# Four buffers of split context instead of three, with contexts 2 to 4 loaded and 2 and 3 split ahead of the attention loop

## What was changed

`c16` gets a fourth buffer. Room for it comes from moving four small tiles of the front part into a region that is used again later, and from a narrower tile of zeros that is read by a broadcast. Contexts 2, 3 and 4 are loaded, and 2 and 3 split, ahead of the loop; inside it, context b + 3 is loaded in steps 3 to 5 of batch b = 2, 3, 4, and context b + 2 is split once the weighted sums of batch b - 2 are done. The split of a context and the spreading of a mask become two functions, and a mask is loaded in step 6 of its batch's second predecessor. The last part of context 1 is transposed in step 4 instead of 6, through bank 7.

```diff
--- before.py
+++ after.py
@@ -128,7 +128,7 @@
 def context_at_step(n):
 
     c, j = n // QT + 1, n % QT
-    at = {4: (0, 6), 5: (1, 6), 6: (2, 6)} if c % 2 == 0 else {2: (0, 7), 3: (1, 7), 6: (2, 6)}
+    at = {4: (0, 6), 5: (1, 6), 6: (2, 6)} if c % 2 == 0 else {2: (0, 7), 3: (1, 7), 4 if c == 1 else 6: (2, 7 if c == 1 else 6)}
     return (c, *at[j]) if c < B and j in at else None
 
 
@@ -211,6 +211,10 @@
         xT = cut([CC, 2, NT * P], F16, 2)
         wp_in = cut([CC, C], F32, 4)
         wpT = cut([CC, C], F32, 4)
+        bproj = cut([C], F32, 4)
+        headmask = cut([HC, VW], F32, 4)
+        den = cut([2 * NT, LH], F32, 4)
+        slots_i = cut([CAP], I32, 4)
         cut = carver(rc)
         Qt = cut([2, B, NQ], F16, 2)
         cut = carver(rc)
@@ -223,19 +227,16 @@
         mb = cut([2, SK], BF16, 2)
         m_in = cut([SK], U8, 1)
 
-        c16 = sb("c16", [P, 3, 2, KT, D], F16)
+        c16 = sb("c16", [P, 4, 2, KT, D], F16)
         W2 = sb("W2", [P, 2, QH, C], F16)
         oT = sb("oT", [P, 2, QH, P], F16)
         x_sb = sb("x_sb", [P, NT, C], F32)
         x1 = sb("x1", [P, NT, C], F32)
-        bproj = sb("bproj", [P, C], F32)
         ident = sb("ident", [P, P], F32)
         ident16 = sb("ident16", [P, P], F16)
         ones16 = sb("ones16", [P, P], F16)
         before = sb("before", [P, P], F16)
-        zero16 = sb("zero16", [P, NT * P], F16)
-        headmask = sb("headmask", [P, HC, VW], F32)
-        slots_i = sb("slots_i", [P, CAP], I32)
+        zero16 = sb("zero16", [P, P], F16)
         slots = sb("slots", [P, CAP], F16)
         in_batch = sb("in_batch", [P, 2], F32)
         valid = sb("valid", [P, 1], F32)
@@ -245,7 +246,6 @@
         rr = sb("rr", [P, 3], F32)
         flag = sb("flag", [P, 2], F32)
         warm = sb("warm", [P, 6], F32)
-        den = sb("den", [P, 2 * NT, LH], F32)
         st = sb("st", [P, NT, 6], F32)
         mv = sb("mv", [P, NT, 2], F32)
         ve = sb("ve", [P, NT], F32)
@@ -405,6 +405,12 @@
             for part in range(3):
                 load_context(1, part)
             load_mask(1)
+            for part in range(3):
+                load_context(2, part)
+            load_mask(2)
+            for b in (3, 4):
+                for part in range(3):
+                    load_context(b, part)
 
             for n in range(TILES + 2):
                 b, j = divmod(n, QT)
@@ -412,10 +418,10 @@
                     transpose_low(n - 2)
                 if 1 <= n <= TILES:
                     transpose_high(n - 1)
-                if b + 2 < B and 3 <= j < 6:
-                    load_context(b + 2, j - 3)
-                    if j == 5:
-                        load_mask(b + 2)
+                if 5 <= b + 3 < B and 3 <= j < 6:
+                    load_context(b + 3, j - 3)
+                if 3 <= b + 2 < B and j == 6:
+                    load_mask(b + 2)
 
             def load_experts(g):
                 e = slice(GE * g, GE * (g + 1))
@@ -486,14 +492,17 @@
             nc.gpsimd.affine_select(out=headmask[:], in_=headmask[:], compare_op=ALU.is_ge, fill=0.0, base=HD - 1,
                                     pattern=[[HD, HC], [0, VW]], channel_multiplier=-1).then_inc(consts_set, 1)
 
-            def split_ctx(b):
+            def split_context(b):
 
                 pool.wait_ge(ctx_dma, 64 * (b + 1))
-                if b >= 3:
-                    pool.wait_ge(pv_done, 2 * b - 4)
-                nc.gpsimd.tensor_copy(c16[:, b % 3, 0], c_in).then_inc(ctx_high, 1)
+                if b >= 4:
+                    pool.wait_ge(pv_done, 2 * b - 6)
+                nc.gpsimd.tensor_copy(c16[:, b % 4, 0], c_in).then_inc(ctx_high, 1)
                 pool.wait_ge(ctx_high, b + 1)
-                nc.gpsimd.tensor_tensor(c16[:, b % 3, 1], c_in, c16[:, b % 3, 0], ALU.subtract).then_inc(ctx_split, 1)
+                nc.gpsimd.tensor_tensor(c16[:, b % 4, 1], c_in, c16[:, b % 4, 0], ALU.subtract).then_inc(ctx_split, 1)
+
+            def spread_mask(b):
+
                 pool.wait_ge(mask_dma, 16 * (b + 1))
                 if b >= 2:
                     pool.wait_ge(masked, QT * (b - 1))
@@ -503,13 +512,18 @@
             pool.wait_ge(filled, front.at("xT", CC - 1) + 1)
             pool.wait_ge(bproj_dma, 16)
             nc.gpsimd.tensor_tensor(x_sb[:], x_sb[:], bproj[:].unsqueeze(1).to_broadcast([P, NT, C]), ALU.add).then_inc(x_biased, 1)
-            split_ctx(0)
-            split_ctx(1)
+            for b in range(2):
+                split_context(b)
+                spread_mask(b)
+            for b in (2, 3):
+                split_context(b)
             pool.wait_ge(scored, 1)
             nc.gpsimd.memset(PH[:, :, SK:SKP], 0.0).then_inc(p_pad, 1)
             nc.gpsimd.memset(PL[:, :, SK:SKP], 0.0).then_inc(p_pad, 1)
             for b in range(2, B):
-                split_ctx(b)
+                spread_mask(b)
+                if b + 2 < B:
+                    split_context(b + 2)
 
             pool.wait_ge(masked, TILES)
             for m, v in ((gs[:, :, G:G + KG], -2 * BIG), (t8, -2 * BIG), (t6, -2 * BIG), (r3[:, :, E:E + 2], -2 * BIG)):
@@ -538,10 +552,12 @@
 
         @block.tensor
         def _(pe):
+            zeros = zero16[:].unsqueeze(1).to_broadcast([P, NT, P])
+
             def stay_warm(bank, n):
 
                 for k in range(n):
-                    nc.tensor.matmul(ps[:, bank, :], zero16[:, 0:P], zero16[:], start=True, stop=True)
+                    nc.tensor.matmul(ps[:, bank, :], zero16[:], zeros, start=True, stop=True)
 
             pe.wait_ge(zero_set, 1)
             stay_warm(7, 8)
@@ -711,7 +727,7 @@
                 for hl in range(2):
                     for t in range(TB):
                         last = nc.tensor.transpose(o[:, P * (TB * hl + t):P * (TB * hl + t + 1)],
-                                                   c16[:, c % 3, hl, TB * u + t, :], ident16[:])
+                                                   c16[:, c % 4, hl, TB * u + t, :], ident16[:])
                 return last
 
             for u in range(NB):
@@ -755,9 +771,8 @@
                     pe.wait_ge(ctx_split, c + 1)
                     if c >= 2:
                         pe.wait_ge(oT_low, 2 * (c - 2) + 1 if bank == 6 else 2 * (c - 3) + 2)
-                elif u == 2 and c % 2:
-                    if c >= 3:
-                        pe.wait_ge(pair_sum, c - 2)
+                elif u == 2 and c % 2 and c >= 3:
+                    pe.wait_ge(pair_sum, c - 2)
                 else:
                     pe.wait_ge(cT_copied, NB * (c - 1) + u)
                 transpose_context(ps[:, bank].bitcast(F16), c, u).then_inc(cT_trans, 1)
@@ -782,7 +797,7 @@
                         pe.wait_ge(lT_dma[p], 16 * transposes(m, p))
                 for t in blocks:
                     for ch, ph in HALVES:
-                        last = nc.tensor.matmul(o, c16[:, (g // 2) % 3, ch, t, :], PT[:, ph, t, cols],
+                        last = nc.tensor.matmul(o, c16[:, (g // 2) % 4, ch, t, :], PT[:, ph, t, cols],
                                                 start=(t == 0 and ch == 0 and ph == 0), stop=(t == KT - 1 and ch == 1))
                 if blocks.stop == KT:
                     last.then_inc(pv_done, 1)
@@ -831,7 +846,7 @@
                     pe.wait_ge(lT_dma[p], 16 * transposes(m, p))
                 for t in range(KT):
                     for ch, ph in HALVES:
-                        last = nc.tensor.matmul(o, c16[:, (B - 1) % 3, ch, t, :], PT[:, ph, t, cols],
+                        last = nc.tensor.matmul(o, c16[:, (B - 1) % 4, ch, t, :], PT[:, ph, t, cols],
                                                 start=(t == 0 and ch == 0 and ph == 0), stop=(t == KT - 1 and ch == 1))
                 last.then_inc(pv_done, 1)
 
@@ -918,7 +933,7 @@
             pe.wait_ge(scores_set, 2)
             dispatch_first(1, range(NT - 1))
             for c in range(CC):
-                nc.tensor.matmul(y_acc[:, c, :], zero16[:, 0:P], zero16[:], start=True, stop=False,
+                nc.tensor.matmul(y_acc[:, c, :], zero16[:], zeros, start=True, stop=False,
                                  skip_group_check=True)
             stay_warm(7, 2)
 
@@ -1067,7 +1082,7 @@
             stay_warm(2, 5)
             pair_step(NG // 2, 1, parts="C")
             for c in range(CC):
-                nc.tensor.matmul(y_acc[:, c, :], zero16[:, 0:P], zero16[:], start=False, stop=True,
+                nc.tensor.matmul(y_acc[:, c, :], zero16[:], zeros, start=False, stop=True,
                                  skip_group_check=True).then_inc(y_filled, 1)
             stay_warm(2, 3)
```

## What the kernel has to compute

```python
x = layernorm(x + linear_attention(x, w_qkv, w_proj, b_proj))          # 8 batches x 56 tokens, 256 channels
x = layernorm(x + cross_attention(x, ctx, mask, Wq, Wk, Wv, Wo))       # ctx: 8 x 1500 x 128
x = layernorm(x + moe(x, ...))                                         # 64 experts, top 6, and a shared one

def cross_attention(text_hidden, vision_tokens, vision_mask, Wq, Wk, Wv, Wo):
    q = (text_hidden @ Wq)                        # 16 heads of 128
    k, v = vision_tokens @ Wk, vision_tokens @ Wv # 8 heads of 128, each for two of q
    scores = jnp.einsum('bhtd,bhsd->bhts', q, k) / scale
    scores = jnp.where(mask, scores, -jnp.inf)
    attn = jax.nn.softmax(scores, axis=-1)
    out = jnp.einsum('bhts,bhsd->bhtd', attn, v)
    return out @ Wo
```

## The kernel as it stood

| | us |
|---|---|
| median of 3 runs (lowest to highest) | 481.13 (478.11 to 481.5) |
| the profiled execution, and its span | 481.39, 479.7 |
| attention loop, first masked tile to the last but one | 73.4 to 322.6 |
| PE busy, of the span | 431.9 (90%) |
| DVE busy | 354.7 (74%) |
| ACT busy | 280.7 (59%) |
| POOL busy | 75.0 (16%) |

### Its profile

How to read it: one execution, slowest core, us unless ns; L and a number is a source line. 1 busy time by engine, 2 the same in 40 slices (tenths; PEclk the granted TensorE clock), 3 DMA queues, 4 the chain that set the end, 5 groups by cost and what they waited for, 6 DMA issues and landing times.

```text
span 479.7 us, 7708 instructions
## 1 busy us (share of the span) xinstructions
PE 431.9 (90%) x2828; PEld 248.4 (52%) x2828; DVE 354.7 (74%) x677; ACT 280.7 (59%) x377; POOL 75.0 (16%) x61
## 2 busy tenths in 40 slices
PE   7997998497989999989999599999987899999992
PEld 4696653143545554445554255545864555555551
DVE  4599558979899879888999678798695455444434
ACT  4553647967968759868679568766432333233340
POOL 6155000023060060140410500000310100000000
PEclk9999999888999999999999999999998999999996
DMA  8941002999999999999999989989999999993201
GB/s 242 371 128 31 1 1 41 199 203 198 217 201 188 173 200 211 203 208 189 200 190 184 191 161 184 170 164 196 243 262 224 257 237 244 240 219 69 45 1 38
DMA packets 234765, 83.03 MB, mean 173 GB/s; under 512 B 194472, under 2 KB 234216, under 8 KB 234472
## 3 DMA queue, kind: packets, MB, share of 16 engines
q1 hardware_dynamic: 234490, 82.31, 84.6%
q10 hardware_dynamic: 238, 0.23, 0.1%
HBM read 33.83 MB, written 0.46 MB: 71 GB/s over the span
## 4 chain that ended last, share of the span: by engine, by line
PE 52%; DVE 21%; SPq 10%; DMA 7%; issue 4%; POOL 3%; ACT 2%; DVEq 0%; POOLq 0%; ACTq 0%
PE ps L785 9%; DVE ra L1459 7%; DVE ra L1434 6%; PE ps L965 4%; PE ps L1007 4%; PE ps L1033 4%; DMA ra<-ra 4%; SPq L394 4%; PE ps L729 4%; SPq L388 3%; PE ps L1018 3%; PE ps L747 3%; PE ps L749 3%; PE ps L748 3%; PE ps L797 2%
## 5 line engine op out<-in xcount | busy, mean ns | idle before, releaser
L1459 DVE SCALAR_TENSOR_TENSOR ra<-ra,rr 128x1500 f16<-128x1500 f32 x56 | 104.1, 1859 | 13.4 <-DMA ra<-ra 10.8
L785 PE MATMUL ps<-ra,c 128*128 128x448 f16 x504 | 106.2, 360 | 1.9 <-DMA ra<-ra 1.9
L1155 ACT ACTIVATE ra<-ra,nm 128x1500 f32<-128x1500 f32 x56 | 86.5, 1545 | 31.9 <-DVE nm L1434 31.8
L1434 DVE CUSTOM_DVE_ANT_0 ra<-ps,rb 128x1500 f32<-128x1500 f32 x56 | 96.3, 1720 | 10.0 <-PE ps L749 8.5
L1164 ACT ACTIVATE ra<-ra,rr 128x1500 f16<-128x1500 f32 x56 | 86.0, 1535 | 19.7 <-issue 16.5
L785 PEld LDWEIGHTS ps<-ra,c 128*128 128x128 f16 x504 | 49.4, 100 | 48.1 <-issue 6.3
L747 PE MATMUL ps<-rb,rc 128*128 128x500 f16 x168 | 63.9, 381 | 8.7 <-ACT rb L1135 6.7
L748 PE MATMUL ps<-rb,rc 128*128 128x500 f16 x168 | 63.7, 379 | 0.0
L749 PE MATMUL ps<-rb,rc 128*128 128x500 f16 x168 | 63.5, 378 | 0.0
L1247 ACT ACTIVATE rb<-ps 128x96 f32<-128x96 f32 x32 | 8.0, 251 | 55.3 <-PE ps L1007 55.3
L494 POOL CAST c<-rb 128x1536 f16<-128x1536 f32 x8 | 12.4, 1546 | 175.0 <-DMA rb<-in_ctx 175.0
(11 more groups left out here) (203 smaller groups left out, 601.5 us busy)
## 6 DMA issues: line engine op xcount, KB each, us to landing
ra<-in_L_ffn_w_gate SPq DMA_DIRECT2D x6, 768.0 KB, 5.1
ra<-in_L_ffn_w_up SPq DMA_DIRECT2D x6, 768.0 KB, 8.2
ra<-in_L_ffn_w_down SPq DMA_DIRECT2D x6, 768.0 KB, 10.0
rb<-in_ctx SPq DMA_DIRECT2D x16, 256.0 KB
ra<-in_L_xattn_Wq SPq DMA_DIRECT2D x1, 2048.0 KB, 11.5
ra<-in_L_xattn_Wo SPq DMA_DIRECT2D x1, 2048.0 KB, 17.8
ra<-ra SPq DMA_TRANSPOSE x124, 4.2
rb<-in_ctx SPq DMA_DIRECT2D x8, 192.0 KB
```

The costliest lines, as they stand in the source:

```text
L785: last = nc.tensor.matmul(o, c16[:, (g // 2) % 3, ch, t, :], PT[:, ph, t, cols], start=(t == 0 and ch == 0 and ph == 0), stop=(t == KT - 1 ...
L1155: nc.scalar.activation(sc[:, n % 3, :], sc[:, n % 3, :], ACT.Exp, bias=nm[:, n % 3:n % 3 + 1], scale=-1.0, accum_out=rs[:, n % 3:n % 3 + 1 ...
L1434: nc.vector.tensor_tensor_reduce(out=sc[:, n % 3, :].rearrange("p (k s) -> p k s", s=KB), in0=ps[:, NB * (n % 2):NB * (n % 2 + 1), 0:KB], ...
L1459: nc.vector.scalar_tensor_tensor(PL[:, m % 2, 0:SK], sc[:, m % 3, :], rr[:, m % 3:m % 3 + 1], PH[:, m % 2, 0:SK], ALU.mult, ALU.subtract). ...
```

## On the chip

Faster: a run takes 2.5% less time than it did.

| | before | changed |
|---|---|---|
| median, us | 480.01 (478.11 to 481.5) | 467.93 (466.43 to 470.31) |
| ratio to before (95% interval) | | 0.9749 (0.9712 to 0.9786) |
| span of the profiled execution | 479.7 | 467.5 |
| TensorE's mean granted clock in it, share of full speed | 0.971 | 0.982 |
| start of the loop (first masking on VectorE) | 73.39 | 72.62 |

A forecast was written before the change was run, and what follows sets the result against it. TensorE and VectorE were taken as nearly balanced in the loop, lengthened by late contexts. Savings of 2.0 and 3.8 us from two pairs of batches plus 3.2 ahead gave 481.1 - 9 = 472 us, 467 to 477.5 in 8 of 10 cases.

The forecast's parts named there:

- What lengthens the loop is a late context: In the loop, contexts 3, 5 and 7 arrive late through SyncE's queue, landing, split and transposes; TensorE's gaps there total 8.2 us.
- A pair of batches then takes 64 us, saving 2.0 and 3.8 us.: Loop from context 3's to context 7's first transposes: two fourteen-step pairs fall from 66.0 and 67.8 us, saving 5.8 in both.
- the four steps that were put at about 17 us: Last four steps before context 7's first transposes at 274.06: they took 20.9 us and should take about 17.
- Ahead of that, 3.2 us.: Before context 3's transposes at 140.25: context 1's copy wait, the lighter DMA queue and context 3's gap together save 3.2 us.
- The wait for context 1's copy: Ahead of 140.25: TensorE's 5.5 us wait for ScalarE's copy goes, though VectorE was busy through most of it; part of 3.2 us.
- It adds nothing inside the loop.: The change adds no work inside the loop; two splits run in the front part beside other work.
- The way to the other side: Waits only move to the transposes of P and early splits slow VectorE in front: about 482 us; within 1% given 0.18.

## Review

### Why the prediction was right in direction and short in size

The forecast was 472 us, 9 us faster, in a range of 467 to 477.5; the kernel took 467.9, 12.1 us faster.

**The main cause.** The kernel before brought contexts too late for TensorE, and context 7 worst of all. Its load was issued in three parts between the transposes of the probabilities, over 12.5 us of SyncE's queue; it landed at 269.3, the split took 4.6 us, and TensorE stood 3.1 us. With the changed kernel as it is, but context 7 alone loaded and split a batch later, the time was 474.8 us against 467.9: 6.9 of the 12.1 us hang on that one context coming earlier. In the traces, the four tiles around it took 24.9 us before, 18.5 changed, and 25.9 with it late again; an estimate of 2.0 us of the last figure is TensorE's clock, which halved behind the wait. In the kernel before, with the splits of contexts 3 to 7 cut to one column each and every load in its old place, the time fell by 6.7 us to 473.7, so the duration of the splits, by the transposes that wait for them and the low halves that they lengthen, is a large part of it. Loads and splits that fall inside the loop without being late are second: with contexts 3 and 4 loaded and context 3 split inside the loop again, the kernel took 470.5 us, 2.5 more, with intervals that overlap.

**"What lengthens the loop is a late context" (odd ones, through queue, landing, split and transposes).** Right as a mechanism. With only three buffers, and the later contexts late again, the kernel took 476.2 us, with TensorE waiting 6.9 us for splits; with four and none late, that wait does not occur.

**"A pair of batches then takes 64 us, saving 2.0 and 3.8 us."** The limit was read well in sum: the pairs, of fourteen tiles each, took 64.9 us (tiles 16 to 30) and 62.2 (30 to 44), and the four steps that were put at about 17 us took 17.4 (tiles 40 to 44). By the maskings, they had taken 65.9 and 67.8 before, so 1.0 and 5.5 us were saved, 6.6 in place of 5.8. The first pair kept a step of 6.6 us, at tile 30, since another context's split still falls there.

**The term that was left out.** The sum ended at context 7's transposes and counted TensorE's idle time, but not its clock. Behind the wait of 3.1 us the granted clock fell to 0.50, the lower of its two levels (1.2 and 2.4 GHz), for some 3.4 us, and the twelve matmuls of a weighted sum took 3.90 us instead of 2.43. The steps of tiles 45 and 46 took 10.65 us before and 9.19 changed: the 1.5 us that the sum left out. With three buffers TensorE waited even longer there, 3.8 us, but the clock stayed at 1.00, and the same two steps took 8.98 us; what lengthened them goes with the clock and not with the wait itself. Over the loop the miss of 2.3 us is these 1.5 us and 0.8 from the two pairs. The clock fell behind this wait in two of the three profiled executions that have it and in none of those without it; what makes it fall is not shown.

The rest of the miss lies outside the loop. The loop began 0.8 us earlier in the profiled execution, 72.6 against 73.4 us; in both the clock was at 0.50 for some 3 us of the front part. Where it was at 1.00 all through the front, the loop began at 71.1 us in the kernel before with its splits in the loop cut to one column, and at 70.4 to 70.6 in three variants of the changed kernel. So 0.5 to 0.8 us may belong to the change; no run separates it.

**"Ahead of that, 3.2 us."** The sum came out right, 3.2 us to tile 16, but by luck, as its parts were not. The wait for context 1's copy, named first, was worth at most 1.1 us at its step and nothing at the end: with that part of the change taken back the kernel took 466.8 us, although TensorE then stood 5.4 us there. VectorE was working through the previous tiles meanwhile, as forecast. The gain came from context 2, whose load and split no longer fall into the first tiles: the step of tile 9 went from 6.87 to 3.73 us, as VectorE neither waited for a transpose (1.36 us) nor ran its low half in 3.38 us instead of 1.78.

**"It adds nothing inside the loop."** Wrong in one place. A split takes time from VectorE where a low half of the probabilities meets it: all four splits in the loop of the changed kernel did so, and four of the six before. Context 4 is now split where VectorE has no other wait, and the low half beside it took 4.29 us: the step of tile 15 went from 4.56 to 7.93 us, while that of tile 16 fell from 6.21 to 3.73, a net loss of 0.9. The Trainium skill, SBUF — State Buffer, section "SBUF: two separate sides", says that a VectorE instruction with two SBUF inputs and a GpSimd instruction that reads SBUF take a shared port pair as an exclusive lock, so that the later one waits for the whole of the earlier. The trace agrees: the low half, which reads the scores and the high half from SBUF, ended 1.57 us behind GpSimd's subtraction, nearly its whole 1.77 us alone; the masking, which reads its scores from PSUM, took 1.72 us in every tile. With the four splits cut to one column each, the loop lost 4.2 us, some 0.7 of them the clock's, and the time went from 467.9 to 465.9 us, with intervals that overlap; half or more of the blocked 8.0 us was hidden behind waits for DMA transposes.

**The way to the other side** (waits moving to the transposes, early splits slowing the front) did not happen. VectorE's wait for transposes fell from 10.8 to 4.1 us, and the loop began no later.

What stays open: how much each of the other contexts owes to lateness and how much to its load in the queue, as only context 7 was tried alone; and how much of the 12.1 us is the clock's. The mean granted clock was 0.968 to 0.981 over the executions of the kernel before and 0.982 to 0.992 over the four of the changed one, whose spans were 467.5 and 468.6 us at 0.982 and 464.7 and 464.9 at 0.989 and 0.992. Part of this may follow from the change, since the clock fell beside waits that the change took out; no run holds the clock fixed.

### What to carry to other kernels

A load that shares an in-order queue with the loop's own transfers lands later than its place in the program suggests; judge it by when its last part lands and what then still has to be done before the first user, and give it one more buffer if that is close. When a wait of TensorE is taken out, look also at the granted clock behind it and at how long the same matmuls take there, and discount an idle time that the other engine works through. Moving GpSimd's work early does not make it free: put it where VectorE waits, or where VectorE's operands come from PSUM.

### What the runs showed of the hardware

- The lock between GpSimd and VectorE works in both directions. In the kernel before, a mask's spreading on GpSimd took 1.44 us in the front and 2.79 us from 109.06, when a low half (107.17 to 110.55) was running; it ended 1.30 us behind it.
- One late context cost 6.9 us, though TensorE's idle time at the split was only 3.7. Beside it the trace shows a low half blocked for 2.4 us, and a granted clock of 0.50 from about 264.5 to 271.3, in which a weighted sum took 4.69 us instead of 2.43. With three buffers TensorE waited 3.8 us for the same context at a clock of 1.00, and the four tiles around it took 2.0 us less.
- The same front part, with the same instructions, ended between 70.6 and 72.6 us in the changed kernel and the three variants that leave the front as it is. It ended at 70.6 where the clock was at 1.00 throughout, at 71.1 and 71.3 where it was at 0.50 for some 3 us from 8, and at 72.6 where that fell from 44. Differences of 2 us are better read from the loop alone, and with its clock, than from the whole time.
